# Tile tables in a routed two-expert layer: one block of VectorE work between steps, or four and five pieces laid between other work

## The chip, the cores and the metric

One Trainium2 chip, one core of it. The metric is the device time of one execution in microseconds (us). The kernel before takes 804.52 us, the median of three runs (804.26 to 807.26).

## The reference

`x` is 64 x 128 tokens of 256 features (8192 tokens). Two residual layers follow each other: a graph layer that mixes the 128 tokens of each batch entry by a normalised adjacency matrix, and a layer of 8 experts of which each token uses the best 2.

```python
x = x + norm_adj @ (layernorm(x) @ weight) + bias            # per batch entry, norm_adj 128x128
xt = layernorm(x)                                            # 8192 x 256
logits = xt @ Wg + bg                                        # 8 experts
top_vals, top_idx = top_k(logits, 2); top_probs = softmax(top_vals)
gate_w = zeros.at[token, top_idx].add(top_probs)
for expert: y += gate_w[:, e] * ((silu(xt @ w1) * (xt @ w3)) @ w2)     # 256 -> 512 -> 256
out = x + y
```

## The kernel before

The tokens go in 16 groups of 512 (`NG = 16`, four tiles of 128 each). For each group the kernel runs the graph layer, the second layer norm, the router and the choice of two experts, and scatters each token's row with GpSimd (`scatter`, L548) into the DRAM region of each of its two experts. The expert layer then runs over 71 tiles of 256 rows taken from these regions (`NT = 71`, the last four of 128 rows). A tile is loaded by SyncE through a transposing DMA, TensorE makes the two up products (L1416, 48 matmuls) and the down product (L1387, 24 matmuls), ScalarE makes the silu (L637) and the float16 high part of each of the four pieces of the hidden layer (L627), VectorE multiplies (`hid`, L1131), makes the low part (`low`, L1117) and scales the result (`scale_y`, L1150), and GpSimd adds the rows to the output with an accumulating indirect DMA (`add`, L562).

The phases overlap. Steps 0 to 5 work on groups alone ("lead"). Each of the steps 6 to 15 ("tiles") takes one new group n and two expert tiles: a, the first, and b, the second; tile a of step n is tile 2(n - 6). Step 16 ("end") has the last two of these tiles, 20 and 21. From tile 22 on there are tiles alone (`tiles_after`), one after the other. Every engine has its instruction order written out by hand; semaphores tie them.

The order in a "tiles" step, by engine:

- TensorE: the graph products z (L1271) and gnn (L1286, L1288) of the group; up of tile a; down of the tile before; `finish(n-1)`, that is turning the rows of group n-1 (L1302) in two halves and the router product (L1320) in two halves; up of tile b with `picks_before(n-1)` in its middle; down of tile a. gnn of token tile t waits for the h1 addition of token tile t-2 (`h1_done`). The third up piece of tile a waits for all four h1 additions of the group.
- VectorE: `residual` for two token tiles (L851, h1 = product + x), `inverse(n-1, 1)` (L840, L841), `statistics1(n+1)`, `residual` for the other two, `inverse(n+1, 0)`, then tile a with `take_target` (L1110, it waits for earlier output additions), `take_rows` (L870, half of the turned rows) and `scale_y`; `route(n-1)`; then tile b with `places(n-1)` in its middle.
- ScalarE: `take_z`, the root for the second norm, `normalise2` (L676, waits for `inverse(n-1, 1)`), the root for the next first norm (waits for `statistics1`), a table load, then tile a with the high parts of the group's rows (L685) laid in between, `take_rows` (L666, the other half), tile b, and `take_z` of the next step.
- GpSimd: `low_parts(n-1)` (L520, four subtractions behind the L685 casts), `add` of tile b of the step before, `note` and the eight scatters of group n-1 (behind `places(n-1)`), `add` of tile a.

Tile tables. Which expert and which rows a tile has depends on the counts of the tokens routed so far. VectorE computes them in tables: `tile_row` (for SyncE's loads), `tile_weights` (for TensorE) and `tile_expert` (for VectorE's `read_meta`). The first five tiles are found in step 4. Tiles 5 to 16 (12 columns) are made by `mid_table(1)` after step 6, tiles 17 to 40 (24 columns) by `mid_table(2)` after step 12, and tiles 41 to 70 (30 columns) by `late_table` after step 16 and by `located` with `half_tiles` after tile 22. `mid_table` is `counted` (L1048 to L1055), `remaining` (L1059, L1060), `shared_out` (L981 to L984), `located` (L992 to L1006, signals `tiles_ready`) and `given_out` (L1064 to L1068). SyncE and TensorE wait for `tiles_ready` only before tiles 5, 17 and 41: SyncE's load of tile 5 stands in step 7 behind tile b's up product, that of tile 17 in step 13. `counted` of the late table also writes `pad_at`, which SyncE reads after the load of tile 24.

Of the kernel before, what the change touches and what calls it, by code (L numbers as in the profile page):

```python
# [41 lines left out]
def build(nc, x, adj, gnn_w, gnn_b, wg, bg, w1, w3, w2, out):  # L42
# [18 lines left out]
    NT = T * TOP // TILE + E - 1  # L61
# [37 lines left out]
    with ExitStack() as ctx:  # L99
# [259 lines left out]
        def is_first(n, k=1):  # L359
            return isinstance(n, int) and n < k  # L360
# [435 lines left out]
        def _(dve):  # L796
# [191 lines left out]
            def located(c0, c1, taken, begin, halves_too=lambda c0, c1: None):  # L988
# [14 lines left out]
                halves_too(c0, c1)  # L1003
# [5 lines left out]
            def half_tiles(c0, c1):  # L1009
# [14 lines left out]
                    expert_tmp[:, 1, :].unsqueeze(1).to_broadcast([P, n, E]), ALU.is_ge))  # L1024
                table.mark(nc.vector.tensor_reduce(tile_tmp[:, 0, 0:n], past[:, 0:n, :], AX_X, ALU.add))
# [52 lines left out]
            def mid_table(times):  # L1078

                begin, end = ENDS[times - 1], ENDS[times]  # L1080
                counted(times + 1, 0)
                remaining()
                shared_out(end - begin, left)
                located(begin, end, coef, first[:, 0:1])
                given_out(end - begin, left)
# [131 lines left out]
            def step(n, par, kind):  # L1217
# [4 lines left out]
                elif kind == "tiles":  # L1222
                    first_of_kind = is_first(n, LEAD + 2)
                    if first_of_kind:
                        low_weights(5)
                    residual(n, par, range(0, 2))
                    if not first_of_kind:
                        inverse(n - 1, 1, std2_ready, norm2_ready)
# [8 lines left out]
                    if n + 1 < NG:  # L1237
                        inverse(n + 1, 0, std1_ready, norm1_ready)
                    tile(*early(n, par, 0), before_y=lambda: take_rows(n - 1))
                    route(n - 1, 1 - par)  # L1240
                    if n == NG - 1:
                        inverse(n, 1, std2_ready, norm2_ready)
                    tile(*early(n, par, 1), midway=lambda: places(n - 1, 1 - par))
                elif n == LEAD:
                    last_lead_step(n, par)
                else:
                    lead_step(n, par)

            phase1_steps(step, lambda: None, mid_table)
            late_table()  # L1250
            tiles_after(dve, tile, {INTERLEAVED: lambda: located(MID, NT, coef, first[:, 0:1], half_tiles)})
# [286 lines left out]
```

## Time and profile before

| what | value |
|---|---|
| median of three runs | 804.52 us |
| profiled execution: device time / span | 803.7 us / 801.9 us |
| TensorE matmul busy | 718.7 us (90%), 6559 instructions |
| VectorE busy | 537.8 us (67%), 1946 instructions |
| ScalarE busy | 415.3 us (52%) |
| GpSimd busy | 403.7 us (50%) |
| granted TensorE clock, mean | 0.961 of full speed |

A step's length is read here between the starts of the first gnn matmul of two steps. In the lines of the timeline the first number is the start, the second the length, both in us; the brackets hold the idle time before and what ended it. Neighbouring instructions of one line are merged (x4 is four of them).

### The profile page before, as it was taken

What the parts mean: (1) busy time and instruction counts of PE and PEld (TensorE: products, weight loads), DVE (VectorE), ACT (ScalarE), POOL (GpSimd) and SP (SyncE); (2) the same over time, 40 slices, a digit from 0 to 9 for tenths busy, and PEclk for the clock granted to TensorE, in tenths of its full rate; (3) what the DMA queues carried; (4) which work ended last, traced back from release to release, by engine and by line L of the source; (5) the groups of instructions that cost most, each with busy time, mean ns of one, the idle gap of its engine ahead of it and who ended that gap; (6) DMA issues with size and microseconds to landing.
All of it is one profiled execution on the core that took longest, in us unless ns stands there. A gap on an engine that the chain in (4) does not pass through costs nothing.

```text
span 801.9 us, 22611 instructions
## 1 busy us (share of the span) xinstructions
PE 718.7 (90%) x6559; PEld 619.7 (77%) x6561; DVE 537.8 (67%) x1946; ACT 415.3 (52%) x1007; POOL 403.7 (50%) x419
## 2 busy tenths in 40 slices
PE   4986455999999999999999999999999999999972
PEld 3875334788887887888788888888888888888962
DVE  4678896778777877687886656556565655656542
ACT  3767793566675766677524434343443434444431
POOL 2267342766676667566665534343443434343332
PEclk9998767899999999999999999999999999999997
DMA  8983152365554656354465555453535445353431
GB/s 283 373 323 109 65 134 74 119 125 128 149 134 96 134 127 140 85 109 102 82 122 129 112 93 75 62 80 57 81 55 78 67 66 75 57 77 56 66 48 20
DMA packets 146562, 87.52 MB, mean 109 GB/s; under 512 B 97585, under 2 KB 138162, under 8 KB 146482
## 3 DMA queue, kind: packets, MB, share of 16 engines
q1 hardware_dynamic: 120306, 50.54, 26.5%
q0 software_dynamic: 26176, 35.94, 24.4%
q8 instruction: 47, 0.77, 0.4%
q14 instruction: 33, 0.27, 0.1%
HBM read 21.88 MB, written 46.47 MB: 85 GB/s over the span
## 4 chain that ended last, share of the span: by engine, by line
DMA 25%; issue 16%; PE 11%; DVE 10%; POOL 4%; ACT 1%; POOLq 1%; DVEq 0%; ACTq 0%
DMA out_dram<-y,target 25%; PE bank L1416 6%; DVE y L1150 5%; POOL out_dram L562 3%; PE bank L1387 3%; PE bank L1288 1%; POOL routed L548 1%; DVE shared L1117 1%; DVE shared L1131 1%; PE bank L1271 1%; PE bank L1320 0%; ACT rows_t L666 0%; DVE stats L832 0%; POOL rows L520 0%; DVE h L851 0%
## 5 line engine op out<-in xcount | busy, mean ns | idle before, releaser
L1416 PE MATMUL bank<-xt,weights 128*128 128x256 f16 (+1 forms) x3408 | 383.1, 271 | 11.1 <-DVE weights L971 9.9
L1416 PEld LDWEIGHTS bank<-xt,weights 128*128 x3408 | 327.5, 98 | 54.3 <-issue 13.1
L562 POOL DMA_INDIRECT out_dram<-y,target x138 | 215.9, 1565 | 270.6 <-DVE y L1150 233.1
L637 ACT ACTIVATE silu<-bank,silu_scale 128x256 f32<-128x256 f32 (+1 forms) x284 | 131.9, 465 | 172.3 <-PE bank L1416 127.7
L1387 PE MATMUL bank<-weights,shared 128*128 x1656 | 192.9, 273 | 4.8 <-DVE shared L1117 1.8
L1387 PEld LDWEIGHTS bank<-weights,shared 128*128 128x128 f16 x1656 | 160.3, 98 | 27.6 <-issue 8.5
L627 ACT CAST shared<-shared 128x256 f16<-128x256 f32 (+1 forms) x284 | 111.8, 394 | 114.9 <-DVE shared L1131 114.6
L548 POOL DMA_INDIRECT routed<-rows,slot_index x128 | 128.4, 1003 | 57.5 <-issue 56.9
L1131 DVE SCALAR_TENSOR_TENSOR shared<-bank,up_scale,silu 128x256 f32<-128x256 f32 (+1 forms) x284 | 129.6, 473 | 22.4 <-ACT silu L637 20.2
L1117 DVE TENSOR_TENSOR shared<-shared 128x256 f16<-128x256 f32 (+1 forms) x284 | 132.9, 468 | 15.7 <-ACT shared L627 3.4
L1110 DVE CAST target<-staged 128x2 uint32<-128x2 int32 (+1 forms) x71 | 12.0, 169 | 136.0 <-DMA out_dram<-y,target 135.9
L1288 PE MATMUL bank<-gw_sb,zt 128*128 128x256 f32 x256 | 77.5, 428 | 0.0
L520 POOL TENSOR_TENSOR rows<-xn,rows 128x256 f16<-128x256 f32 x64 | 47.2, 941 | 57.0 <-ACT rows L685 56.9
L1150 DVE TENSOR_SCALAR y<-bank,gate 128x256 f32<-128x256 f32 x138 | 60.5, 478 | 8.3 <-PE bank L1387 7.9
L1288 PEld LDWEIGHTS bank<-gw_sb,zt 128*128 128x128 f32 x256 | 46.2, 201 | 12.6 <-issue 1.6
L658 ACT COPY zt<-bank 128x256 f32<-128x256 f32 x64 | 23.4, 367 | 45.6 <-PE bank L1271 44.6
L1271 PE MATMUL bank<-adj_t,xn 128*128 128x128 f32 x256 | 40.4, 295 | 6.9 <-ACT xn L619 6.8
L1271 PEld LDWEIGHTS bank<-adj_t,xn 128*128 128x128 f32 x256 | 38.6, 209 | 9.7 <-ACT xn L619 3.7
L851 DVE TENSOR_TENSOR h<-bank,xg 128x256 f32<-128x256 f32 x56 | 22.9, 415 | 27.2 <-PE bank L1288 27.2
L676 ACT ACTIVATE xn<-h,shift,inv_std 128x256 f32<-128x256 f32 x64 | 35.5, 594 | 9.8 <-DVE shift L841 9.8
L1320 PE MATMUL bank<-wg,rows_t 128*128 128x8 f16 x384 | 13.3, 167 | 27.8 <-ACT rows_t L666 20.5
L1320 PEld LDWEIGHTS bank<-wg,rows_t 128*128 128x128 f16 x384 | 11.3, 97 | 31.2 <-ACT rows_t L666 23.4
(166 smaller groups left out, 542.9 us busy)
## 6 DMA issues: line engine op xcount, KB each, us to landing
weights<-in_L_ffn_W_dram SPq DMA_DIRECT2D x24, 512.0 KB, 9.4
out_dram<-h SPq DMA_DIRECT2D x16, 512.0 KB, 3.7
xg<-in_x_dram SPq DMA_DIRECT2D x14, 512.0 KB, 5.3
out_dram<-y,target POOLq DMA_INDIRECT x138
routed<-pad_rows SPq DMA_DIRECT2D x8, 264.0 KB, 3.1
routed<-rows,slot_index POOLq DMA_INDIRECT x128, 2.5
xt<-routed SPq DMA_TRANSPOSE x71
xr<-routed SPq DMA_DIRECT2D x67, 8.0 KB
```

The lines of the kernel that those rows point to most:

```text
L520: nc.gpsimd.tensor_tensor(rows16[:, n % ROWS, t, D:2 * D], xn2[:, par, t, :], rows16[:, n % ROWS, t, 0:D], ALU.subtract).then_inc(low_read ...
L548: pool.indirect_dma_start(routed, bass.IndirectOffsetOnAxis(ap=slot_index[:, n % ROWS, k, t:t + 1], axis=0), rows[:, n % ROWS, t, :], None ...
L562: pool.indirect_dma_start(out, bass.IndirectOffsetOnAxis(ap=target[:, par, c:c + 1], axis=0), y[:, par, c, :], None, compute_op=ALU.add).t ...
L627: nc.scalar.copy(hh[:, par, 0, hc, 0:width(i)], hid[:, hc, 0:width(i)]).then_inc(hid_high, 1)
L637: nc.scalar.activation(silu[:, hc % 2, 0:width(i)], bank[hc][:, 0:width(i)], ACT.Silu, scale=silu_scale[:, 0:1]).then_inc(silu_ready, 1)
L1117: nc.vector.tensor_tensor(hh[:, par, 1, hc, s], hid[:, hc, s], hh[:, par, 0, hc, s], ALU.subtract).then_inc(hid_low, 1)
L1131: nc.vector.scalar_tensor_tensor(hid[:, hc, 0:width(i)], bank[hc][:, TILE:TILE + width(i)], up_scale[:, 0:1], silu[:, hc % 2, 0:width(i)], ...
L1150: scaled = nc.vector.tensor_scalar(y[:, par, c, :], y_bank(i, par, c), gate[:, par, c:c + 1], None, ALU.mult)
L1271: mm = nc.tensor.matmul(bank[t % 2][:, c * P:(c + 1) * P], xn[:, par, t, c * P:(c + 1) * P], adj_t[:, :], start=True, stop=True)
L1288: mm = nc.tensor.matmul(o, zt[:, t % 2, c * P:(c + 1) * P], gw_sb[:, c, :], start=False, stop=(c == KC - 1))
L1387: mm = nc.tensor.matmul(y_bank(i, par, c), hh[:, par, a, hc, c * P:(c + 1) * P], halves[:, bass.ds(w + ((4 + b) * PIECE + hc * D), D)], st ...
L1416: mm = nc.tensor.matmul(bank[hc][:, side * TILE:side * TILE + width(i)], halves[:, bass.ds(w + ((2 * side + a) * PIECE + k * HID + hc * P) ...
```

## The change

The same instructions are made, in the same order among themselves, but at other places of VectorE's order. In step 7 and in step 13 the four pieces of a middle table are laid in as follows: `mid_begun` (`counted`, `remaining`) after the first two `residual` tiles; `mid_shared` right before tile a; `mid_located` between `route(n-1)` and tile b; `mid_given` after tile b. The late table is cut in five, one after each of the tiles 22 to 26: `late_table`, `rows_of`, `halves_shared`, `half_tiles`, `written`. Before, the first stood ahead of tile 22 and the other four in one after it. TensorE, ScalarE, GpSimd and SyncE programs are the same as before; so is the place of the count matmul (L1360) on TensorE.

```diff
+            def mid_begun(times):
                 counted(times + 1, 0)
                 remaining()
-                shared_out(end - begin, left)
-                located(begin, end, coef, first[:, 0:1])
-                given_out(end - begin, left)
+            def mid_shared(times):
+                shared_out(ENDS[times] - ENDS[times - 1], left)
+            def mid_located(times):
+                located(ENDS[times - 1], ENDS[times], coef, first[:, 0:1])
+            def mid_given(times):
+                given_out(ENDS[times] - ENDS[times - 1], left)
...
+                    times = COUNTED.index(n - 1) if n - 1 in COUNTED[1:] else None
...
                     residual(n, par, range(0, 2))
+                    if times is not None:
+                        mid_begun(times)
...
                         inverse(n + 1, 0, std1_ready, norm1_ready)
+                    if times is not None:
+                        mid_shared(times)
                     tile(*early(n, par, 0), before_y=lambda: take_rows(n - 1))
                     route(n - 1, 1 - par)
+                    if times is not None:
+                        mid_located(times)
...
                     tile(*early(n, par, 1), midway=lambda: places(n - 1, 1 - par))
+                    if times is not None:
+                        mid_given(times)
...
-            phase1_steps(step, lambda: None, mid_table)
-            late_table()
-            tiles_after(dve, tile, {INTERLEAVED: lambda: located(MID, NT, coef, first[:, 0:1], half_tiles)})
+            phase1_steps(step, lambda: None, lambda times: None)
+            tiles_after(dve, tile, {INTERLEAVED: late_table,
+                                    INTERLEAVED + 1: lambda: rows_of(MID, NT, coef, first[:, 0:1]),
+                                    INTERLEAVED + 2: lambda: halves_shared(MID, NT),
+                                    INTERLEAVED + 3: lambda: half_tiles(MID, NT),
+                                    INTERLEAVED + 4: lambda: written(MID, NT)})
```

`rows_of` holds the first six instructions of `located`, `written` its last two; `halves_shared` holds the first seven of the old `half_tiles`, and the new `half_tiles` the other eleven.

## Rows read from the trace of the kernel before

**Rows 1.** Windows: steps 7, 8, 13, tiles 22 and 23; busy by engine, PEclk, DMA

```profile
149.55:178.31 28.76, 26.27 (x226) 21.59 (x226) 22.76 (x98) 17.40 (x41) 20.12 (x23) 0.94 0.54 121
178.31:203.62 25.31, 24.59 (x225) 20.85 (x226) 19.87 (x78) 17.33 (x41) 17.40 (x21) 1.00 0.56 126
...
306.04:335.01 28.97, 26.29 (x226) 21.69 (x226) 22.26 (x98) 17.39 (x41) 17.70 (x21) 0.94 0.49 114
...
404.75:412.61 7.86, 7.86 (x75) 7.03 (x73) 6.68 (x26) 3.20 (x9) 5.97 (x9) 1.00 0.50 91
412.61:421.16 8.55, 8.03 (x74) 6.96 (x72) 7.80 (x35) 1.15 (x3) 4.32 (x4) 1.00 0.78 138
```

**Rows 2.** Timeline, start of step 13: the second middle table and what waits

```profile
306.00 0.16 DVE L1048 COPY count<-bank 128x8 f32<-128x8 f32 x1
...
307.19 0.23 DVE L981 TENSOR_TENSOR upto<-up_to,left 128x64 f32<-128x64 f32 x1
...
308.10 0.35 DVE L992 TENSOR_REDUCE tile_expert<-past 128x24 f32<-128x192 f32 x1
...
309.92 0.16 DVE L1064 TENSOR_TENSOR expert_tmp<-left,ends 128x8 f32<-128x8 f32 x1
...
310.86 0.76 DVE L851 TENSOR_TENSOR h<-bank,xg 128x256 f32<-128x256 f32 x2
...
311.43 0.26 PE L1286 MATMUL bank<-bias,ones 3*128 3x256 bf16 x1 [1.91 <-DVE h L851]
```

**Rows 3.** Timeline, step 8 (no table in it), from normalise2 to the router

```profile
182.45 1.09 ACT L676 ACTIVATE xn<-h,shift,inv_std 128x256 f32<-128x256 f32 x2 [0.25 <-DVE shift L841]
...
187.52 0.40 ACT L627 CAST shared<-shared 128x256 f16<-128x256 f32 x1
...
188.35 3.13 POOL L520 TENSOR_TENSOR rows<-xn,rows 128x256 f16<-128x256 f32 x4
...
189.77 2.00 DVE L1117 TENSOR_TENSOR shared<-shared 128x256 f16<-128x256 f32 x1
...
192.20 0.40 ACT L627 CAST shared<-shared 128x256 f16<-128x256 f32 x1 [0.91 <-DVE shared L1131]
...
193.74 0.76 PE L1320 MATMUL bank<-wg,rows_t 128*128 128x8 f16 x24 [0.66 <-ACT rows_t L666]
```

**Rows 4.** The page, part 5: the low-part subtractions; busy, mean ns, idle before

```profile
L1117 DVE TENSOR_TENSOR shared<-shared 128x256 f16<-128x256 f32 (+1 forms) x284 | 132.9, 468 | 15.7 <-ACT shared L627 3.4
```

**Rows 5.** Timeline, step 8, tile b: the first scatter, and the start of step 9

```profile
200.52 1.06 POOL L548 DMA_INDIRECT routed<-rows,slot_index  x1 [0.71 <-issue]
...
203.15 0.82 ACT L658 COPY zt<-bank 128x256 f32<-128x256 f32 x2 [1.53 <-PE bank L1271]
```

**Rows 6.** Timeline, step 7: GpSimd's adds, its subtractions, the target and the router

```profile
161.43 1.58 POOL L562 DMA_INDIRECT out_dram<-y,target  x1 [0.30 <-ACT rows L685]
...
162.43 3.51 POOL L520 TENSOR_TENSOR rows<-xn,rows 128x256 f16<-128x256 f32 x4
...
167.29 0.17 DVE L1110 CAST target<-staged 128x2 uint32<-128x2 int32 x1 [0.49 <-DMA out_dram<-y,target]
...
168.34 0.76 PE L1320 MATMUL bank<-wg,rows_t 128*128 128x8 f16 x24 [0.66 <-ACT rows_t L666]
```

**Rows 7.** Timeline, step 13: the router

```profile
325.05 0.76 PE L1320 MATMUL bank<-wg,rows_t 128*128 128x8 f16 x24 [0.66 <-ACT rows_t L666]
```

**Rows 8.** Timeline, tiles 22 to 24: both parts of the late table

```profile
405.92 0.26 DVE L1048 COPY count<-bank 128x8 f32<-128x8 f32 x1
...
407.94 0.41 DVE L984 TENSOR_TENSOR past<-tile_no,ends 128x240 f32<-128x240 f32 x1
...
413.81 0.40 DVE L992 TENSOR_REDUCE tile_expert<-past 128x30 f32<-128x240 f32 x1
...
419.94 0.17 DVE L1006 TENSOR_SCALAR tile_weights<-tile_expert 128x30 int32<-128x30 f32 x1
...
421.16 4.10 PE L1416 MATMUL bank<-xt,weights 128*128 128x256 f16 x36 [0.53 <-DVE shared L1131]
```

More of the change, by code:

```diff
@@ L986, in shared_out, with rows_of @@
                     ends[:, :].unsqueeze(1).to_broadcast([P, n, E]), ALU.is_ge))
-            def located(c0, c1, taken, begin, halves_too=lambda c0, c1: None):
+            def rows_of(c0, c1, taken, begin):
                 n = c1 - c0
@@ L1002, in located, with written @@
                                                           tile_tmp[:, 2, 0:n], ALU.add, ALU.mult))
-                halves_too(c0, c1)
+            def written(c0, c1):
+                n = c1 - c0
                 nc.vector.scalar_tensor_tensor(tile_row[:, c0:c1], tile_expert[:, c0:c1], float(REGION),
@@ L1007, in located, with halves_shared @@
                                         float(2 * SLOT), ALU.min, ALU.mult).then_inc(tiles_ready, 1)
-            def half_tiles(c0, c1):
+            def located(c0, c1, taken, begin):
+                rows_of(c0, c1, taken, begin)
+                written(c0, c1)
+            def halves_shared(c0, c1):
                 n = c1 - c0
@@ L1024, in half_tiles @@
                     expert_tmp[:, 1, :].unsqueeze(1).to_broadcast([P, n, E]), ALU.is_ge))
+            def half_tiles(c0, c1):
+                n = c1 - c0
                 table.mark(nc.vector.tensor_reduce(tile_tmp[:, 0, 0:n], past[:, 0:n, :], AX_X, ALU.add))
@@ L1076, in early_table @@
                 given_out(EARLY, whole)
-            def mid_table(times):
-                begin, end = ENDS[times - 1], ENDS[times]
+            def mid_begun(times):
                 counted(times + 1, 0)
                 remaining()
-                shared_out(end - begin, left)
-                located(begin, end, coef, first[:, 0:1])
-                given_out(end - begin, left)
+            def mid_shared(times):
[4 more added lines that the diff above has]
+                given_out(ENDS[times] - ENDS[times - 1], left)
             def late_table():
```

## The prediction

> **What bounds the kernel now.** First read the windows by step: a clean "tiles" step (8) takes 25.31 us with TensorE busy for 24.59 of it; the two steps that a middle table precedes (7 and 13) take 28.76 and 28.97, and TensorE's busy time there includes a stretch at the lower clock (the mean granted clock is 0.94 against 1.00) [rows 1]. In the tile-only part a tile takes 7.86, TensorE busy throughout, and the one with the long half of the late table in it takes 8.55 [rows 1]. Then read the timeline of the table: VectorE works on it from 306.00 to 310.86 while the graph products are ready, the first h1 comes only behind it, and TensorE stands 1.91 us for that h1 [rows 2]. So what the tables cost today is 28.76 - 25.31 = 3.45, 28.97 - 25.31 = 3.66, and 8.55 - 7.86 = 0.69, together 7.80 us. That is the most that moving them can give back. What it really gives depends on the chains inside a step, since the same 4.9 us of VectorE work then stand in one.
>
> **The pieces, from the second table** [rows 2]: `mid_begun` 307.19 - 306.00 = 1.19; `mid_shared` 308.10 - 307.19 = 0.91; `mid_located` 309.92 - 308.10 = 1.82; `mid_given` 310.86 - 309.92 = 0.94. The first table is 12 columns wide instead of 24; I take it as equal. No instruction is added.
>
> **`mid_begun` and `mid_shared`, ahead of tile a.** `mid_begun` pushes back `inverse(n-1, 1)`, for which ScalarE already waits 0.25 us in a clean step, so nothing covers it there: everything behind `normalise2` on ScalarE starts 1.19 later. `mid_shared` pushes back VectorE's part of tile a by another 0.91; ScalarE's first high part starts at 187.52, right behind silu and hid, and has no slack either. So ScalarE runs some 2.10 late up to its last high part. There it has slack in a clean step: 0.91, waiting for a hid [rows 3]. That wait comes from one VectorE subtraction (L1117) that takes 2.00 us, and it ends with GpSimd's four L520 (188.35 to 191.48) [rows 3]; the mean of its line is 0.47 [rows 4]. With ScalarE late, the L685 casts come late and the L520 are spaced out, so this block should go. I get, from 187.52 + 2.10 on with the same lengths, the copy of the turned rows about 1.45 later than clean, and the router product at 193.74 + 1.45 = 195.2 on the clock of step 8. The fourth h1 comes 1.2 later too; by my reading of step 8 that is still half a us ahead of tile a's third up piece, which waits for it.
>
> The Trainium skill (SBUF — State Buffer, SBUF: two separate sides) says that a VectorE instruction with two SBUF inputs and a GpSimd instruction share one port pair, and that whoever comes first keeps it for that one instruction. By it a subtraction would wait for one L520 at most. The trace differs: 2.00 us is 1.5 more than the mean, two L520 and not one (four in 3.13) [rows 3, 4]. By the rule steps 8 and 14, below, would cost some 0.3 each and not 0.9, and the whole be 1.2 us faster than by the row; the third rival takes that mechanism up.
>
> **Step 13.** A clean step's router lies 193.74 - 178.31 = 15.43 behind its start. With 1.45 more it comes at 306.04 + 16.88 = 322.92, against 325.05 today [rows 7]: 2.13 us won.
>
> **Step 7 is not a clean step.** Here GpSimd is late by itself. Step 6 has the scatters of two groups in it (sixteen), and the queue goes on without a gap to the add at 161.43 and the L520 at 162.43 [rows 6]. No table stands in that chain. On step 8's clock this is 162.43 + (178.31 - 149.55) = 191.19, 2.84 us behind the 188.35 of step 8 [rows 3]. The four L520 end near 165.6 at best, the second half of the rows can be turned only then, and VectorE's low part, blocked beside them, lets ScalarE go on at about 165.8; with hid, high part, tanh and the copy of 1.0 us the router comes at about 168.0. VectorE's own half hangs on the target at 167.29, which waits for the landing of the add of 161.43 (5.86 us later) [rows 6]: today the router comes 1.05 behind it, and with ScalarE's half there earlier I take some 0.75, 168.05. Today it is 168.34 [rows 6]. So of 3.45 us only 0.3 come back at the router. Bounds: 0 (the target lands as today and the block is whole) and 1.3 (an estimate: the add lands a us sooner, since h1's store and x's load now start ahead of it, and the subtraction slips between).
>
> **`mid_located`, between route and tile b**, pushes tile b on VectorE by 1.82. ScalarE follows through the high parts to its `take_z`, before which it has 1.53 idle [rows 5]. VectorE comes to route some 0.1 later against TensorE than in a clean step, so 1.82 + 0.1 - 1.53 = 0.4 us are lost at the next step's gnn; in step 7, where it doesn't, 0.2 (its table is the narrower one). Bounds 0.2 to 0.7. SyncE's wait for `tiles_ready` (tiles 5 and 17) comes behind tile b's up product, some 1 us after the table is there; what is queued behind it is one load for the next step's second tile: nothing.
>
> **What `mid_located` does to the next step.** `places(n-1)` stands in tile b and moves back by 1.8. The first scatter starts at 200.52 in a clean step, with places and note ready at the same time, so it moves too, by 0.9 to 1.8. Behind it GpSimd has eight scatters and two adds back to back, up to the L520 of the next step. I take 1.2 relative to TensorE. In a clean step there is no room: the L520 start at 188.35 behind the adds, and by step 7's distances the last add stands 1.00 ahead of them and lands 5.86 later, at 193.2, with the router at 193.74 [rows 3, 6]. So in steps 8 and 14 the second half of the router waits for a later landing (0.3 to 0.9), and the subtraction beside the L520 is held to their end (ScalarE's copy about 1.0 later), or it comes just ahead of them (nothing). I take 0.9 for each; bounds 0.3 and 1.6.
>
> **`mid_given`** ends before the first h1 can matter: gnn of the third token tile needs it at 311.43 - 1.91 = 309.52, 3.5 us after the step's start at 306.04 [rows 1, 2]. Nothing; if that idle were gone, 0.9.
>
> **The late table.** Its first part (405.92 to 408.35) cost nothing: that tile took 7.86 [rows 1, 8]. The second part is 26 instructions in 6.2 us (413.81 to 420.0) and made TensorE wait (0.53 shown; 0.69 in the tile's time) [rows 1, 8]. Cut in 6, 7, 11 and 2 it has no piece over 11/26 x 6.2 = 2.6 us, the length that was already hidden. All 0.69 comes back (0.5 to 0.8). `pad_at` is written 8 us later, but SyncE would read it no earlier than after tile 24's load, so some 2 us of its queue's slack go and no tile load moves. From there to tile 66 TensorE is busy throughout; the saving reaches the end.
>
> **Sum.** Steps 7 and 8: 0.3 - 0.2 - 0.9 = -0.8. Steps 13 and 14: 2.13 - 0.4 - 0.9 = +0.8. Late: +0.7. Together 0.7 us faster: 803.7 - 0.7 = 803.0 for the profiled execution, which lies 0.8 below the median of 804.52; so 803.8 for the median.
>
> **Rivals.** (1) The full gain: the pieces hide in VectorE's idle time. VectorE is busy only 19.87 of 25.31 us [rows 1], but ScalarE's 0.25 wait and the gapless queue of GpSimd speak against it. 804.5 - 7.8 = 796.7; half of it (ScalarE catches up, GpSimd doesn't bind) 800.6. Chance 0.12 for anything from 800.4 down. (2) A loss: the third instruction of `mid_shared` has two SBUF inputs and meets the first L520 in step 13 (188.4 on step 8's clock); if VectorE is then held to the end of two of them, 1.2 us more go down the whole ScalarE chain, and with steps 8 and 14 at their bound of 1.6: step 7 and 8 -1.8, step 13 and 14 2.13 - 1.2 - 0.4 - 1.6 = -1.1, late +0.7: 2.2 slower, 806.7. It decides once the pieces and what they delay cost more than 3.9 us per table. A TensorE wait near 2 us could cost clock on top: behind the 1.91 us wait the mean fell to 0.94 over 28.97 us, 1.7 us of full-speed time [rows 1, 2]. Chance 0.16, of which 0.07 beyond 4 us. (3) GpSimd holds VectorE for single instructions only and adds land early in step 7: steps 7 and 8 1.3 - 0.2 - 0.3 = +0.8, steps 13 and 14 2.13 - 0.4 - 0.3 = +1.4, late +0.7: 2.9 faster, 801.6. Chance 0.27. My forecast, between 802.5 and 805.5, has 0.45.
>
> **Range and chances.** Forecast, third rival and the near side of the second: 800.6 to 806.4. About 0.5% (4.0 us) is what a measurement of this kernel can tell from no change. Faster by more 0.14, slower by more 0.07, within 0.79.
>
> **What would show it.** Steps 7 and 13 without the wait for h1 and at full clock, but with a longer wait at the router (L1320): 27 us for step 13, over 28 for step 7 whose router still comes at about 168; steps 8 and 14 near 26.2; tile 23 at 7.86. GpSimd's L520 of step 7 still at 162.4. If step 7 falls to 26, the claim that GpSimd bounds it is wrong; if step 8 stays at 25.3, the claim that a late `places` costs a step later is.

## The result and the profile after

The changed kernel takes 810.35 us, the median of eight runs (806.77 to 813.68), against 805.74 for eight runs of the kernel before (804.26 to 809.36). The ratio is 1.0047 with a 95% interval of 1.0024 to 1.0070: about half a per cent slower. Forecast was 803.8, range 800.6 to 806.4. Run again with the last group of experiments, the ratio was 1.0026 (1.0010 to 1.0043).

The profiled execution took 813.68 us, 10.0 more than that of the kernel before. Not all of this is the change's. Step 7 starts at 152.90 instead of 149.55 [rows 1], but it starts at 153.3 in another profiled execution of the kernel before as well: the lead phase differs from one execution to the next. And step 11, which no table touches, took 27.69 instead of 25.38 in this execution, and 25.25 in the next one of the same kernel; its lines stand in the last section. So the steps are compared one by one.

The windows of the changed kernel: steps 7, 8, 13 and 14, then tile 23. Columns: us, busy time (and instructions) of PE, PEld, DVE, ACT and POOL, granted clock, DMA share, GB/s.

```profile
152.90:180.95 28.05, 25.45 (x225) 20.61 (x226) 21.78 (x91) 17.11 (x41) 18.65 (x22) 1.00 0.53 116
180.95:210.03 29.08, 26.45 (x226) 21.82 (x226) 21.36 (x84) 17.43 (x41) 18.98 (x22) 0.94 0.52 120
...
314.11:343.98 29.87, 26.46 (x225) 21.71 (x226) 23.07 (x94) 17.18 (x41) 17.46 (x21) 0.94 0.49 108
343.98:369.70 25.72, 24.65 (x226) 20.90 (x226) 20.73 (x82) 17.23 (x41) 17.90 (x21) 1.00 0.50 110
...
422.74:430.60 7.86, 7.86 (x74) 7.04 (x72) 6.63 (x26) 3.20 (x9) 4.59 (x4) 1.00 0.73 135
```

A step's length less TensorE's busy time is what it waited; the busy time grows where the clock is low. Read so against [rows 1]:

| step | length before, after | waited before, after | PE busy before, after |
|---|---|---|---|
| 7 | 28.76, 28.05 | 2.49, 2.60 | 26.27, 25.45 |
| 8 | 25.31, 29.08 | 0.72, 2.63 | 24.59, 26.45 |
| 13 | 28.97, 29.87 | 2.68, 3.41 | 26.29, 26.46 |
| 14 | 25.31, 25.72 | 0.71, 1.07 | 24.60, 24.65 |

The four steps together are 4.37 us longer, 3.11 of it waiting and 1.26 busy time. Tile 23 is 0.69 shorter, as forecast. That leaves 3.7, or 0.46% of 803.7. Most of the loss is in step 8, 3.77 us longer, which has no table before it and had run at full clock; step 13 adds 0.90 and step 14 0.41, and step 7 gives 0.71 back.

The timeline of the changed kernel in step 8, from the first scatter of group 7 to the second half of the router (L1352 now, L1320 before) and the up product behind it:

```profile
179.49 1.06 POOL L548 DMA_INDIRECT routed<-rows,slot_index  x1 [2.50 <-issue]
...
191.71 1.57 POOL L562 DMA_INDIRECT out_dram<-y,target  x1 [0.30 <-issue]
192.74 3.12 POOL L520 TENSOR_TENSOR rows<-xn,rows 128x256 f16<-128x256 f32 x4
194.07 2.41 DVE L1137 TENSOR_TENSOR shared<-shared 128x256 f16<-128x256 f32 x2
...
196.47 0.46 PE L1352 MATMUL bank<-wg,rows_t 128*128 128x8 f16 x12
198.09 0.17 DVE L1130 CAST target<-staged 128x2 uint32<-128x2 int32 x1 [1.61 <-DMA out_dram<-y,target]
198.94 0.46 PE L1352 MATMUL bank<-wg,rows_t 128*128 128x8 f16 x12 [2.02 <-DVE rows_t L870]
199.26 4.45 PE L1448 MATMUL bank<-xt,weights 128*128 128x256 f16 x24
```

The scatters start 1.46 ahead of the step's start at 180.95; before it was 178.31 - 175.11 = 3.20. GpSimd goes without a gap to the last add, VectorE waits for its landing 6.38 us later (191.71 to 198.09), and its half of the turned rows reaches TensorE 2.02 late. Then the 24 matmuls of tile b's up product take 4.45 us; at full clock they take 2.78 (below).

The timeline of the changed kernel in step 13, from `normalise2` to the same product:

```profile
319.51 1.09 ACT L676 ACTIVATE xn<-h,shift,inv_std 128x256 f32<-128x256 f32 x2 [1.51 <-DVE shift L841]
...
324.15 1.69 DVE L984 TENSOR_TENSOR past<-tile_no,ends 128x192 f32<-128x192 f32 x1
324.33 2.01 POOL L520 TENSOR_TENSOR rows<-xn,rows 128x256 f16<-128x256 f32 x2
...
327.15 0.41 ACT L627 CAST shared<-shared 128x256 f16<-128x256 f32 x1 [2.66 <-DVE shared L1151]
...
330.29 0.67 POOL L520 TENSOR_TENSOR rows<-xn,rows 128x256 f16<-128x256 f32 x1 [0.98 <-ACT rows L685]
331.01 0.62 PE L1334 MATMUL bank<-ident,rows 128*128 128x128 f16 x8 [1.54 <-POOL rows L520]
332.60 0.76 PE L1352 MATMUL bank<-wg,rows_t 128*128 128x8 f16 x24 [0.96 <-ACT rows_t L666]
```

ScalarE waits 1.51 instead of 0.25 for `inverse(n-1, 1)`, then 2.66 for a hid that stands behind `mid_shared`, whose last instruction ran beside two L520 and took 1.69 us instead of 0.36. Its casts of the rows are late, so the last L520 is late; TensorE waits 1.54 to turn the rows and another 0.96 for ScalarE's copy of them. The router comes 18.49 behind the step's start (314.11), against 19.01 before and 16.88 in the forecast. The step is longer even so, because the slow stretch of TensorE, which lay ahead of the router before (the last four gnn matmuls took 2.07 us instead of 1.13), now lies behind it (4.45 instead of 2.78).

### The profile page after: what moved, and what is told of

Read it like the earlier page. It is cut to its first block, busy times and chain, and to the rows that moved or that the text cites. A ratio compares the mean times of both kernels' runs of the same rounds, so it can differ in the third digit from the quotient of the medians.

```text
span 811.9 us, 22619 instructions
## 1 busy us (share of the span) xinstructions
PE 726.7 (90%) x6560; PEld 624.5 (77%) x6561; DVE 541.9 (67%) x1946; ACT 415.1 (51%) x1007; POOL 403.3 (50%) x419
## 4 chain that ended last, share of the span: by engine, by line
DMA 25%; issue 15%; DVE 5%; PE 5%; POOL 4%; POOLq 1%; ACT 0%; DVEq 0%; ACTq 0%
DMA out_dram<-y,target 25%; DVE y L1170 4%; POOL out_dram L562 3%; PE bank L1448 2%; PE bank L1419 1%; PE bank L1320 1%; POOL routed L548 0%; POOL rows L520 0%; DVE shared L1137 0%; POOLq L560 0%; DVE target L1130 0%; PE bank L1352 0%; ACT rows_t L666 0%; DVEq L317 0%; PE bank L1303 0%
## 5 line engine op out<-in xcount | busy, mean ns | idle before, releaser
L1448 PE MATMUL bank<-xt,weights 128*128 128x256 f16 (+1 forms) x3408 | 389.1, 274 | 10.5 <-DVE weights L971 9.9
L1137 DVE TENSOR_TENSOR shared<-shared 128x256 f16<-128x256 f32 (+1 forms) x284 | 134.9, 475 | 15.4 <-ACT shared L627 3.3
L1320 PE MATMUL bank<-gw_sb,zt 128*128 128x256 f32 x256 | 78.4, 432 | 0.0
L520 POOL TENSOR_TENSOR rows<-xn,rows 128x256 f16<-128x256 f32 x64 | 47.6, 959 | 57.9 <-ACT rows L685 57.8
L1320 PEld LDWEIGHTS bank<-gw_sb,zt 128*128 128x128 f32 x256 | 46.7, 203 | 12.7 <-issue 1.6
L1352 PE MATMUL bank<-wg,rows_t 128*128 128x8 f16 x384 | 13.7, 168 | 30.9 <-ACT rows_t L666 20.1
L1352 PEld LDWEIGHTS bank<-wg,rows_t 128*128 128x128 f16 x384 | 11.5, 97 | 34.4 <-ACT rows_t L666 22.6
```

The lines of the kernel that those rows point to most:

```text
L520: nc.gpsimd.tensor_tensor(rows16[:, n % ROWS, t, D:2 * D], xn2[:, par, t, :], rows16[:, n % ROWS, t, 0:D], ALU.subtract).then_inc(low_read ...
L1137: nc.vector.tensor_tensor(hh[:, par, 1, hc, s], hid[:, hc, s], hh[:, par, 0, hc, s], ALU.subtract).then_inc(hid_low, 1)
L1320: mm = nc.tensor.matmul(o, zt[:, t % 2, c * P:(c + 1) * P], gw_sb[:, c, :], start=False, stop=(c == KC - 1))
L1448: mm = nc.tensor.matmul(bank[hc][:, side * TILE:side * TILE + width(i)], halves[:, bass.ds(w + ((2 * side + a) * PIECE + k * HID + hc * P) ...
```

## The experiments

They share one table. The column "steps" is the sum of steps 7, 8, 13 and 14 less the 108.35 of the kernel before, in the profiled execution of each.

| kernel | 7, 8, 13, 14 (us) | steps | time, ratio to before (95%) |
|---|---|---|---|
| late table alone | 28.76, 25.32, 29.01, 25.39 | +0.1 | 807.06, 0.9985 (0.9969 to 1.0001) |
| middle tables alone | 28.48, 28.95, 28.51, 26.18 | +3.8 | 811.47, 1.0035 (1.0019 to 1.0052) |
| pieces in idle slots | 29.98, 25.84, 25.68, 25.39 | -1.5 | 804.59, 0.9954 (0.9934 to 0.9975) |
| second table in slots | 28.76, 25.32, 25.96, 25.31 | -3.0 | 802.84, 0.9942 (0.9920 to 0.9963) |
| `located` behind tile b | 28.36, 26.10, 29.89, 25.37 | +1.4 | 808.93, 1.0004 (0.9985 to 1.0023) |
| `shared` early | 30.58, 25.53, 28.16, 26.25 | +2.2 | 808.55, 1.0004 (0.9986 to 1.0023) |
| both moved | 30.63, 25.32, 29.40, 25.38 | +2.4 | 808.67, 0.9999 (0.9981 to 1.0018) |
| `located` inside alone | 29.91, 25.56, 26.11, 27.65 | +0.9 | 808.10, 1.0001 (0.9982 to 1.0021) |
| changed kernel again | 28.45, 29.29, 28.50, 26.34 | +4.2 | 810.12, 1.0026 (1.0010 to 1.0043) |
| kernel before again | 28.73, 25.31, 29.04, 25.30 | 0.0 | 809.03, a single run |

The kernel before had 807.9, 808.43 and 807.95 in the three groups. In its second execution these four steps repeat within 0.1 us.

**The two halves of the change.** The late table alone:

```diff
                     residual(n, par, range(0, 2))
-                    if times is not None:
-                        mid_begun(times)
...
+            def mid_table(times):
+                mid_begun(times)
+                mid_shared(times)
+                mid_located(times)
+                mid_given(times)
-            phase1_steps(step, lambda: None, lambda times: None)
+            phase1_steps(step, lambda: None, mid_table)
             tiles_after(dve, tile, {INTERLEAVED: late_table,
```

> Only the late table is cut in five; the two middle tables stay in one piece between the steps. Theory A (the late cut gives back its 0.69 us, the loss comes all from the middle tables): 0.7 us faster than before, tile 23 takes 7.86 us instead of 8.55, steps 7 and 13 still near 28.8. Rival B (the loss comes with any shift of VectorE's order, or from what differs between executions): as slow as the changed kernel, 4 us over before.

and the middle tables alone:

```diff
+            def late_rest():
+                rows_of(MID, NT, coef, first[:, 0:1])
+                halves_shared(MID, NT)
+                half_tiles(MID, NT)
+                written(MID, NT)
...
             phase1_steps(step, lambda: None, lambda times: None)
-            tiles_after(dve, tile, {INTERLEAVED: late_table,
-                                    INTERLEAVED + 1: lambda: rows_of(MID, NT, coef, first[:, 0:1]),
...
+            late_table()
+            tiles_after(dve, tile, {INTERLEAVED: lambda: late_rest()})
```

> Only the middle tables are cut and laid into steps 7 and 13; the late table is as before. Theory A: 4 to 6 us slower than before, with TensorE waits of over 1.5 us at the turned rows or the router product in steps 8 and 13 and a stretch at the lower clock behind each. Rival B: no different from the version with the late cut alone.

The loss is in the middle tables: alone they are slower by 0.35% (0.19 to 0.52), and the late table alone isn't slower at all. Step 8 is 28.95 in this execution too, so it is the change's and no accident.

**The delay of `places` by itself.** The kernel before, with nine linked additions of 8 columns (1.8 us) between `route` and tile b of step 10, where no table stands:

```diff
                     route(n - 1, 1 - par)
+                    if n == 10:
+                        for _ in range(9):
+                            table.link(nc.vector.tensor_tensor(spare[:, :], expert_no[:, :], region_of[:, :], ALU.add))
```

> The kernel before, with nine chained VectorE additions of 8 columns on a spare buffer between route and tile b of step 10 alone: 1.8 us, the length of mid_located. Their result is used by nothing. Theory A (a later places costs a step later): step 10 about 0.4 us longer, step 11 longer by 2 to 4, since GpSimd's scatters and adds come 1.7 later, the adds land later, TensorE waits over 1.5 us for the second half of the turned rows and its clock falls; in all 2 to 4 us slower. Rival D (the delay is absorbed, and step 8's loss in the changed kernel was of this table's own making): 0 to 1 us slower.

Its time was 812.81 us in six runs, ratio 1.0059 (1.0038 to 1.0080), 4.8 us over before; the profiled execution was the fastest of the six (808.59), and what the others lost beyond the steps below isn't shown. Step 10 kept its length (25.96; 25.68 and 25.98 in two executions of the kernel before) and step 11 went from 25.38 to 27.91. Its timeline in step 11 (lines one higher than before's in the helpers) shows step 8's picture:

```profile
267.71 1.57 POOL L563 DMA_INDIRECT out_dram<-y,target  x1 [0.30 <-issue]
268.73 3.13 POOL L521 TENSOR_TENSOR rows<-xn,rows 128x256 f16<-128x256 f32 x4
270.09 2.40 DVE L1118 TENSOR_TENSOR shared<-shared 128x256 f16<-128x256 f32 x2
...
273.29 0.17 DVE L1111 CAST target<-staged 128x2 uint32<-128x2 int32 x1 [0.80 <-DMA out_dram<-y,target]
274.14 0.49 PE L1324 MATMUL bank<-wg,rows_t 128*128 128x8 f16 x12 [1.21 <-DVE rows_t L871]
274.49 4.11 PE L1420 MATMUL bank<-xt,weights 128*128 128x256 f16 x24
```

The L520 start 11.7 behind the step's start, against 9.9 to 10.2 in the executions without a delay. So 1.8 us of VectorE work there cost nothing where they stand and 2.5 us a step later: 1.06 of added waiting, with one wait of 1.21, and 1.47 of busy time, most of it in a slow product of 4.11. The later L520 are the delay's own; the slow product alone would not prove it, since the changed kernel's step 11 had one of 4.32 with its L520 on time. The same kernel gave a measure of the clock in step 13. The table stands between the steps there as in the kernel before, and TensorE waits 1.96 for h1 as in [rows 2], but this time the clock stayed up. Windows of steps 13 and 11:

```profile
310.60:338.00 27.40, 24.67 (x225) 20.73 (x226) 22.43 (x99) 17.29 (x41) 17.77 (x21) 1.00 0.55 121
...
257.00:284.90 27.90, 26.10 (x225) 21.64 (x226) 20.79 (x81) 17.37 (x41) 18.96 (x22) 0.94 0.56 121
```

27.40 against 28.97 with 2.73 and 2.68 of waiting: 1.6 of the 3.66 us that I read as the price of a table was clock.

**The delay of ScalarE's chain by itself.** The kernel before, with six such additions ahead of `inverse(n-1, 1)` and four ahead of tile a in step 10, each of 8 columns:

```diff
                     residual(n, par, range(0, 2))
+                    if n == 10:
+                        for _ in range(6):
+                            table.link(nc.vector.tensor_tensor(spare[:, :], expert_no[:, :], region_of[:, :], ALU.add))
...
+                    if n == 10:
+                        for _ in range(4):
...
                     tile(*early(n, par, 0), before_y=lambda: take_rows(n - 1))
```

> The kernel before, with six chained VectorE additions on a spare buffer ahead of inverse(n-1, 1) and four more right before tile a, in step 10 alone: 1.2 and 0.8 us, the lengths and places of mid_begun and mid_shared without their two-input instruction beside GpSimd's subtractions. Theory A (what they delay is ScalarE's chain to the turned rows): the router product of step 10 comes 1.4 to 1.6 later, TensorE waits over 1 us more at the second half of the turned rows and at the router; step 10 takes 27 to 29 us instead of 25.7, depending on whether the clock falls; 1.5 to 3 us slower in all. Rival: ScalarE's 0.9 us of slack and the spaced subtractions take it up, under 0.7 us slower.

It took 811.42 us, ratio 1.0043 (1.0026 to 1.0060); step 10 took 29.87. Its timeline in step 10:

```profile
240.39 1.09 ACT L677 ACTIVATE xn<-h,shift,inv_std 128x256 f32<-128x256 f32 x2 [1.45 <-DVE shift L842]
...
244.51 2.53 DVE L1245 TENSOR_TENSOR spare<-expert_no,region_of 128x8 f32<-128x8 f32 x4
245.13 1.88 POOL L521 TENSOR_TENSOR rows<-xn,rows 128x256 f16<-128x256 f32 x2
...
248.01 0.40 ACT L628 CAST shared<-shared 128x256 f16<-128x256 f32 x1 [2.64 <-DVE shared L1132]
...
251.15 0.67 POOL L521 TENSOR_TENSOR rows<-xn,rows 128x256 f16<-128x256 f32 x1 [0.99 <-ACT rows L686]
251.88 0.62 PE L1309 MATMUL bank<-ident,rows 128*128 128x128 f16 x8 [1.58 <-POOL rows L521]
253.52 0.76 PE L1327 MATMUL bank<-wg,rows_t 128*128 128x8 f16 x24 [1.02 <-ACT rows_t L667]
254.14 4.45 PE L1423 MATMUL bank<-xt,weights 128*128 128x256 f16 x24
```

The router comes 18.5 behind the step's start (235.0), some 3 later than in a clean step (15.43). This is step 13 of the changed kernel once more, but it isn't the clean separation that was meant. The six additions took 1.15 us, and four should have taken 0.8; they took 2.53, because the third and fourth stood beside GpSimd's first two subtractions and were held, though their operands are only 8 columns wide. So this run has a delay of 2.0 us and a hold of 1.8 on top, as the changed kernel has both, and ScalarE's wait for a hid is as long (2.64 against 2.66). It shows that the loss of step 13 needs no table; it doesn't tell the delay from the hold. The run with `shared` early, below, takes the hold out.

**Which piece does it.** `located` behind tile b, so that `places` is not held:

```diff
                     route(n - 1, 1 - par)
-                    if times is not None:
-                        mid_located(times)
...
                     if times is not None:
+                        mid_located(times)
                         mid_given(times)
```

> The changed kernel, but with mid_located moved from between route and tile b to behind tile b, ahead of mid_given; places and GpSimd's scatters are then not delayed. Theory A (mid_located's harm is the later landing of the adds in the step after): steps 8 and 14 back at 25.3 to 25.7, steps 7 and 13 as in the changed kernel; 3 to 4 us faster than the changed kernel, so about as fast as before. Rival F (the harm is mid_shared and mid_begun alone): within 1 us of the changed kernel, step 8 still near 29.

Step 8 fell from 29.08 to 26.10 and step 14 to 25.37; step 13 stayed at 29.89. The first shows that most of step 8's loss hangs on `mid_located` ahead of `places`. In the 0.8 that stay GpSimd isn't late, its L520 start 10.1 behind the step's start as in a clean step; but the last add took 6.44 us to land (190.48 to 196.92), and TensorE waited 0.46 for it. `shared` right behind `mid_begun`, ahead of the work GpSimd meets:

```diff
                         mid_begun(times)
+                        mid_shared(times)
...
-                    if times is not None:
-                        mid_shared(times)
                     tile(*early(n, par, 0), before_y=lambda: take_rows(n - 1))
```

> The changed kernel, but with mid_shared right behind mid_begun, so that its two-input instruction no longer stands where GpSimd's first subtraction of step 13 starts. Theory A: that instruction is back to 0.4 us from 1.69; step 13 falls from 29.9 to 27 to 28 us, step 8 stays near 29; 1 to 3 us faster than the changed kernel. Against it: h1 of the third and fourth token tile come 0.9 later, and TensorE's third up piece of tile a may wait 0.5 for them.

Both of these moves:

> Both moves at once: mid_begun and mid_shared together behind the first two h1, mid_located and mid_given behind tile b. Theory A: the two gains add up; steps 7 and 13 at 27 to 28, steps 8 and 14 at 25.3 to 25.7; 1 to 3 us faster than the kernel before. Rival: ScalarE's lateness of 2.1 us ahead of the router, which both versions keep, still costs TensorE a wait near 2 us and its clock, and nothing is won over before.

In step 13 of `shared` early the instruction of 1.69 us is back at 0.36 (L984 at 315.92), and the first half of the router comes at 327.79 - 310.4 = 17.4 behind the start instead of 18.5. ScalarE's first high part is 2.2 us later than in a clean step, close to the forecast's 2.10, where it was 3.8 later in the changed kernel. But ScalarE now waits longer for its first input, TensorE waits for h1 in tile a, the second half of the router waits for the landing of an add (18.2 instead of 18.8), and step 7 pays (30.58). At full clock step 13 took 28.16 here and 28.50 in the changed kernel's second execution. The timeline of `shared` early in step 13:

```profile
315.92 0.36 DVE L984 TENSOR_TENSOR past<-tile_no,ends 128x192 f32<-128x192 f32 x1
...
316.73 1.09 ACT L676 ACTIVATE xn<-h,shift,inv_std 128x256 f32<-128x256 f32 x2 [2.44 <-DVE shift L841]
...
319.75 2.79 PE L1447 MATMUL bank<-xt,weights 128*128 128x256 f16 x24 [0.70 <-DVE h L851]
321.22 1.32 POOL L520 TENSOR_TENSOR rows<-xn,rows 128x256 f16<-128x256 f32 x2
```

Each move alone stands at 1.0004 of the kernel before, where the changed kernel stood at 1.0047 and, run again, at 1.0026; against the second figure the intervals overlap. Both together give no more that shows (0.9999), and not the 1 to 3 us over the kernel before that were expected. With `shared` early TensorE waits 1.69 us in step 7 for VectorE's half of the turned rows (1.79 with both moves), and that half waits for an add that lands 6.82 us after its issue (163.19 to 170.01). Leaving `begun` and `shared` between the steps, with `located` inside:

```diff
                     residual(n, par, range(0, 2))
-                    if times is not None:
-                        mid_begun(times)
...
-                    if times is not None:
-                        mid_shared(times)
...
+            def two_pieces(times):
+                mid_begun(times)
+                mid_shared(times)
-            phase1_steps(step, lambda: None, lambda times: None)
+            phase1_steps(step, lambda: None, two_pieces)
```

> The middle tables' first two pieces stand together between the steps, where the whole table stood before; mid_located and mid_given are at the changed kernel's places, between route and tile b and behind tile b. The late table is as before. Theory A: steps 7 and 13 start with a wait for h1 shorter by 2.8 (none to speak of is left), lose 0.4 to 1 at their end; steps 8 and 14 longer by 1 to 3.8 as in delay_places; in all between 1 us faster and 2 us slower than before. Rival G (mid_located costs nothing when the first two pieces don't stand ahead of tile a): 5 to 6 us faster.

Step 13 fell to 26.11: a block of 2.1 us between steps costs 0.8 at most, since the other two pieces stand in the same step. Step 7 took 29.91, with TensorE waiting 1.39 for an L520; all its waiting together is 2.48, as before the change, and the 1.2 us over before are busy time at a mean clock of 0.89. And step 14 rose to 27.65. Its L520 start 11.8 behind the step's start, as they do in three more of these executions (middle tables alone, `shared` early, the changed kernel again); there step 14 took 26.18 to 26.34 at full clock. So a late `places` costs step 14 some 0.9 to 1.0 with the clock kept and 2.3 with the clock lost (0.94). In the changed kernel's first profiled execution it lost only 0.4, and its L520 start 354.43 - 343.98 = 10.45 behind the start, against 10.04 clean. Its step 13 was 1.4 us longer than that of the second (29.87 against 28.50), which would let GpSimd catch up by about as much; that is a reading, and no run tests it.

**Pieces where VectorE waits.** `mid_begun` ahead of the first h1 of steps 7 and 13 and `mid_shared` ahead of the second, while TensorE still works on the products; the rest ahead of the same two additions of steps 8 and 14; the late table cut as in the change:

```diff
-            def residual(n, par, tiles=range(G)):
+            def residual(n, par, tiles=range(G), ahead=lambda t: None):
                 for t in tiles:
+                    ahead(t)
...
+                if n - 1 in COUNTED[1:]:
+                    times = COUNTED.index(n - 1)
+                    return lambda t: mid_shared(times) if t else mid_begun(times)
+                if n - 2 in COUNTED[1:]:
...
+                        if t == 0:
+                            rows_of(begin, end, coef, first[:, 0:1])
+                        else:
+                            written(begin, end)
+                            mid_given(times)
```

> The late cut as in the change; the middle tables' four pieces stand where VectorE waits for the graph products in a clean step: mid_begun ahead of the first h1 and mid_shared ahead of the second in step 7 (and 13), the first six instructions of mid_located ahead of the first h1 and the rest with mid_given ahead of the second in step 8 (and 14). Theory A (a piece costs what it delays in the chains, and nothing where VectorE idles over 1.2 us): steps 7, 8, 13 and 14 near 25.5 each, except step 7 that GpSimd's queue holds at 27 to 28; 5 to 7 us faster than before. Rival C (GpSimd's queue and the landing adds hold step 7 and what follows wherever the pieces stand): at most 2 us faster.

Step 13 fell to 25.68: 3.3 of its 3.66 us came back. Step 7 did not: it took 29.98. The timeline of this kernel in step 7:

```profile
163.81 1.58 POOL L562 DMA_INDIRECT out_dram<-y,target  x1 [0.30 <-issue]
164.81 3.50 POOL L520 TENSOR_TENSOR rows<-xn,rows 128x256 f16<-128x256 f32 x4
167.22 0.61 PE L1343 MATMUL bank<-ident,rows 128*128 128x128 f16 x8 [1.46 <-POOL rows L520]
```

GpSimd's L520 stand 12.9 behind the step's start, as before the change (162.43 - 149.55 = 12.88 [rows 6]), and now TensorE, which comes earlier, waits for them. The window of this step:

```profile
151.87:181.85 29.98, 27.42 (x225) 22.54 (x226) 20.44 (x86) 17.39 (x41) 20.23 (x23) 0.89 0.51 108
```

The waiting in this step is 2.56 us against 2.49 before. The 1.2 us that it is longer are TensorE's busy time at a mean clock of 0.89. So the last version leaves the first table in one block, where GpSimd's lateness hides it, and puts only the second into the slots (`COUNTED[2:]` for `COUNTED[1:]` above, and all four pieces of the first between the steps):

> As idle_slots, but the first middle table stays in one piece between steps 6 and 7 as in the kernel before; only the second goes into the slots of steps 13 and 14, and the late table is cut. Theory A (GpSimd's queue holds step 7 wherever the first table stands, so moving it can only lose): step 7 back at 28.8 us and at full clock from the router on, step 8 at 25.3, step 13 at 25.7; 4 to 5.5 us faster than before, 1 to 2 faster than idle_slots. Rival E (all pieces in slots gain alike): 1.5 to 2 us slower than idle_slots.

It has the lowest ratio: 802.84 us against 808.43, 0.9942 (0.9920 to 0.9963). The interval overlaps that of the pieces in idle slots (0.9934 to 0.9975), so the times don't decide between the two; step by step, 7 and 8 are 1.7 us shorter here and 13 is 0.3 longer. Its windows of steps 7 and 13, and its timeline at the start of step 13:

```profile
151.40:180.10 28.70, 26.23 (x225) 21.50 (x226) 22.70 (x98) 17.33 (x41) 20.06 (x23) 0.94 0.54 121
308.70:334.60 25.90, 24.87 (x225) 20.73 (x226) 21.55 (x86) 17.12 (x41) 17.64 (x21) 1.00 0.54 117
```

```profile
308.63 0.16 DVE L1061 COPY count<-bank 128x8 f32<-128x8 f32 x1
...
310.10 0.42 DVE L852 TENSOR_TENSOR h<-bank,xg 128x256 f32<-128x256 f32 x1 [0.31 <-PE bank L1336]
...
310.94 0.36 DVE L985 TENSOR_TENSOR past<-tile_no,ends 128x192 f32<-128x192 f32 x1
...
311.81 0.42 DVE L852 TENSOR_TENSOR h<-bank,xg 128x256 f32<-128x256 f32 x1 [0.51 <-PE bank L1336]
```

VectorE still waits 0.31 and 0.51 us for TensorE behind these two pieces: here they really are free. Steps 13 and 14 give 3.0 us and the late table 0.7, together 3.7 or 0.46%, inside the interval.

**Both kernels again.**

> The changed kernel once more, for how its steps repeat between executions. The result stands if it is again 0.2 to 0.7% over the kernel before; step 8 near 29 and step 13 near 30 again if they are the change's own, otherwise 25.5 to 28 at random.

> The kernel before once more. Steps 7 and 13 at 28.8 and 29.0 and the others at 25.3 to 26.1 again, if these lengths are the program's and not the execution's.

Windows of the changed kernel's second execution, steps 8 and 13, and its timeline in step 13:

```profile
180.50:209.80 29.30, 26.46 (x225) 21.85 (x226) 21.39 (x85) 17.44 (x41) 19.01 (x22) 0.94 0.54 119
311.70:340.20 28.50, 24.98 (x226) 20.75 (x226) 22.09 (x92) 17.09 (x41) 16.39 (x20) 1.00 0.52 108
```

```profile
321.66 1.70 DVE L984 TENSOR_TENSOR past<-tile_no,ends 128x192 f32<-128x192 f32 x1
...
328.54 0.62 PE L1334 MATMUL bank<-ident,rows 128*128 128x128 f16 x8 [1.41 <-POOL rows L520]
330.12 0.76 PE L1352 MATMUL bank<-wg,rows_t 128*128 128x8 f16 x24 [0.96 <-ACT rows_t L666]
330.74 2.78 PE L1448 MATMUL bank<-xt,weights 128*128 128x256 f16 x24
```

The waiting in step 13 repeats (3.5 against 3.41), the held instruction too; the clock doesn't (24.98 busy against 26.46). At the same clock step 13 is about a us longer than before the change: 28.50 against the 27.40 of the kernel with the delay in step 10, both at 1.00, and 29.87 against 28.97 at 0.94.

## Why the prediction was wrong

Forecast were 0.7 us won, measured in the steps and tile 23 of the profiled execution are 3.7 lost. Of the 4.4 between them, step 8 has 2.9 and step 13 has 2.6; steps 7 and 14 came out 0.6 and 0.5 better than forecast.

The first error: "in steps 8 and 14 ... I take 0.9 for each; bounds 0.3 and 1.6". The mechanism was right, and for step 8 the size was wrong: it cost 3.77. TensorE's waiting there grew by 1.91, 1.0 more than forecast, and two terms account for it. I took 1.2 of `mid_located`'s 1.82 as the delay of GpSimd; it was 3.20 - 1.46 = 1.74 us at the scatters and 1.75 at the L520 (192.74 - 180.95 = 11.79, against 188.35 - 178.31 = 10.04), since the queue has no gap in which to make it up. I took step 7's 5.86 for the landing; it was 6.38. The other 1.86 are busy time: behind the wait of 2.02 the clock fell. That half I had named ("a TensorE wait near 2 us could cost clock on top") and left out of the sum and its bounds, in a step that had run at full clock. The isolated delay (step 11 +2.5) shows the mechanism without a table. For step 14 the 0.9 was about right wherever the clock was kept (0.9 to 1.0 in three executions). The longer landing isn't explained: it was 6.23 to 6.58 in step 8 of the changed kernel, its second execution and the middle tables alone, and at most 5.0 in step 14 of four executions with the L520 just as late.

The second error: "ScalarE runs some 2.10 late up to its last high part", and so "the copy of the turned rows about 1.45 later than clean". In step 13 ScalarE's first high part came 327.15 - 314.11 = 13.04 behind the step's start, against 187.52 - 178.31 = 9.21 [rows 1, 3]: 3.83 late. The pieces are the 2.1; L984, held beside two L520, is 1.69 - 0.36 = 1.33, and the copy behind it, 0.51 us long instead of 0.17, is 0.34. From there the chain ran nearly as I had it: the router came 3.06 late (18.49 against 15.43), so 0.77 were taken up on the way where I had 0.65. The 1.61 by which the router missed its 16.88 are thus the hold, which I had seen, priced at 1.2 in the second rival, and put at nothing in the sum. With L984 free (`shared` early) the high part was 2.2 late and the router's first half came at 17.4. How much of that step's length the hold is worth isn't told apart, since moving the piece made TensorE wait elsewhere. A gain at the router was also not a gain of the step: 0.52 were left of the 2.13 there, and the step is 0.90 longer, since the low clock now came behind the router.

The third error: 3.45 and 3.66 us were read as waits that a moved table removes. With the clock kept up, the same wait in step 13 makes a step of 27.40, so a table costs 2.1 us there, and the other 1.6 come with the clock. They are won only if no wait that lowers it appears instead. In step 7 it was won (busy 26.27 to 25.45) and in step 8 lost again (24.59 to 26.45). Not all of step 7's is the change's either: with its table still in one block it took 27.93 at full clock in the run with ScalarE's chain delayed in step 10.

Two smaller terms. `mid_located` was to cost 0.2 and 0.4 at the end of its own step; no wait shows there in either step, and the isolated delay left step 10 as long as it was. And by "step 7's distances" the last add of a clean step was to land at 193.2; VectorE's cast of the target, which waits for it, ran at 192.97 without idling, so it had landed within 5.64 us.

What held. Step 7 is bound by GpSimd: the L520 came 12.75 behind its start (12.88 before). The router's first half came 16.98 behind it (18.79 before), but its second only 18.12 (19.11), held by the landing of the add; the step is 0.7 shorter where 0.1 was forecast, inside the bounds. The late table gave its 0.69, with tile 23 at 7.86; by the times alone it is 0.15%, with an interval that just takes in no change. `places` costs a step later. `mid_given` cost nothing that shows. The rivals: the full gain fell, but nearly all of it is to be had for the second table in other slots (25.68 and 25.96). The loss was the right rival in sign and in both mechanisms, the hold and the clock, and was given too little (0.16, and 2.2 us where the eight runs gave 4.6).

## What to carry to other kernels

Work moved off one engine's gap goes ahead of something else: before moving it, list every chain that starts behind the new place, through all engines, and look for the next wait of the moved engine on another one; pieces that fit into such a wait are free, and others pay. A delay put into an in-order queue without gaps comes out at its far end, here a step later and at its full length. Price a wait of TensorE with and without the loss of clock, and give a stretch that now runs at full clock the risk of losing it. A contention that is known well enough to be a rival belongs in the sum, or needs a reason why not. And read the trace of an isolating experiment too: the one meant to leave the hold out had it in.

## What was not expected of the hardware

**VectorE is held beyond one GpSimd instruction.** L984, with two SBUF inputs, takes 0.36 us alone and 1.69 or 1.70 in four executions in which two L520 stood beside it; the two L520 took 2.01 or 2.02 there, and 1.32 with L984 elsewhere. The 1.33 us on top is as long as two L520 of 0.67. It doesn't take a wide operand: the additions of 8 columns were held by 1.8 us beside two L521. The Trainium skill (SBUF — State Buffer, SBUF: two separate sides) has the loser wait for one instruction of the holder; the measurement decides for more than one. By the records L984 was also the first to start (324.15, the L520 at 324.33) and was held all the same. Beside four L520, two low-part subtractions took 2.41, against a mean near 0.47 each [rows 4].

**The clock follows waits, but not each time.** Behind TensorE waits of 2.02 and 1.54 us near the router the next 24 matmuls took 4.45 instead of 2.78; behind 1.21, 4.11. Behind a wait of 1.41 in the same place of the same kernel as the one of 1.54 they took 2.78, and a wait of 1.96 for h1 in step 13, behind which the mean clock of the step was 0.94 in two executions of the kernel before, once left it at 1.00. Nor has a wait to be long. In step 14 of `located` inside alone the waits were 0.54 and 0.60 and the 24 matmuls took 4.41; in step 14 of the changed kernel again they were 0.54 and 0.61, and the matmuls took 2.78. And the changed kernel lost 2.3 us in step 11, where nothing was moved:

```profile
276.45 0.17 DVE L1130 CAST target<-staged 128x2 uint32<-128x2 int32 x1 [0.94 <-DMA out_dram<-y,target]
...
277.30 0.46 PE L1352 MATMUL bank<-wg,rows_t 128*128 128x8 f16 x12 [0.73 <-DVE rows_t L870]
277.62 4.32 PE L1448 MATMUL bank<-xt,weights 128*128 128x256 f16 x24
```

What decides it stays open.

**A landing varies by more than a microsecond.** From the issue of the last accumulating add before the router to the release of the target it took 5.86 us in step 7 [rows 6], 6.38 in step 8 of the changed kernel, 6.68 in the step 11 just shown, 6.82 in step 7 with `shared` early, and 5.0 in step 14 of the changed kernel again. What sets it isn't shown.
